# Issuing the first-layer weight loads of a feed-forward stage from ScalarE's DMA queue

**Profile.** How to read it: one execution, slowest core, us unless ns; L and a number is a source line. 1 busy time by engine, 2 the same in 40 slices (tenths; PEclk the granted TensorE clock), 3 DMA queues, 4 the chain that set the end, 5 groups by cost and what they waited for, 6 DMA issues and landing times.

```text
span 3418.5 us, 42660 instructions; the slowest of 8 cores (3407.8 to 3418.5 us)
## 1 busy us (share of the span) xinstructions
PE 2708.2 (79%) x10596; PEld 1111.1 (33%) x10596; DVE 1139.3 (33%) x2114; ACT 1433.1 (42%) x1895; POOL 360.3 (11%) x413
## 2 busy tenths in 40 slices
PE   0288888888888888888889468888787888888887
PEld 0033333333333333333333123333333333333333
DVE  8622122222222222211111343444444353535333
ACT  1156665666557556757779211121212121212121
POOL 4310101001100110010000011010101010100100
PEclk9977877787768767768889668998988898989898
DMA  4321111111012111100000434453636454545343
GB/s 129 93 75 53 32 52 47 53 55 52 29 41 72 50 32 33 27 24 14 12 14 15 102 91 117 131 132 105 166 75 163 105 153 113 145 117 146 96 133 90
DMA packets 343406, 271.89 MB, mean 80 GB/s; under 512 B 278401, under 2 KB 278657, under 8 KB 341122
## 3 DMA queue, kind: packets, MB, share of 16 engines
q1 hardware_dynamic: 316162, 184.60, 20.5%
q0 software_dynamic: 27008, 84.57, 8.4%
HBM read 218.39 MB, written 50.59 MB: 79 GB/s over the span
## 4 chain that ended last, share of the span: by engine, by line
PE 67%; DVE 9%; issue 9%; ACT 6%; POOL 4%; DMA 3%; DVEq 0%; ACTq 0%; POOLq 0%; SPq 0%
PE ps_big L712 15%; PE ps_big L1060 13%; PE ps_big L1039 13%; PE ps_b L653 7%; PE ps_a L653 6%; PE ps_tbf L618 4%; ACT ar L720 3%; POOL ar L889 2%; ACT ar L726 2%; PE ps_tbf L938 2%; PE ps_tbf L505 2%; DMA ar<-x_in 2%; PE ps_tbf L555 2%; PE ps_a L825 2%; POOL ar L609 1%
## 5 line engine op out<-in xcount | busy, mean ns | idle before, releaser
L726 ACT ACTIVATE ar<-ps_big 128x1024 bf16<-128x1024 f32 x896 | 877.6, 1023 | 483.0 <-PE ps_big L712 472.5
L712 PE MATMUL ps_big<-ar,ar 65*128 65x512 bf16 (+3 forms) x2304 | 780.5, 420 | 46.3 <-ACT ar L726 32.3
L1039 PE MATMUL ps_big<-ar,ar 128*128 128x512 bf16 x2048 | 506.8, 412 | 103.1 <-ACT ar L1047 87.4
L1060 PE MATMUL ps_big<-ar,ar 128*128 128x512 bf16 x2048 | 461.2, 387 | 0.7 <-DVE ar L1072 0.4
L653 PE MATMUL ps_b<-ar,ar 128*65 128x512 bf16 (+3 forms) x1280 | 420.5, 414 | 16.6 <-DVE ar L732 16.3
L1047 ACT ACTIVATE ar<-ps_big,b_sb,alpha_sb 128x512 bf16<-128x512 f32 x256 | 197.3, 779 | 463.7 <-PE ps_big L1039 463.5
L653 PE MATMUL ps_a<-ar,ar 128*65 128x512 bf16 (+3 forms) x1024 | 346.0, 425 | 54.3 <-DVE ar L732 54.3
L732 DVE TENSOR_TENSOR ar<-ar,tril 128x128 bf16<-128x128 bf16 x512 | 113.7, 224 | 759.7 <-ACT ar L720 724.0
L712 PEld LDWEIGHTS ps_big<-ar,ar 65*128 65x128 bf16 x2304 | 198.9, 106 | 432.6 <-issue 392.6
L1039 PEld LDWEIGHTS ps_big<-ar,ar 128*128 128x128 bf16 x2048 | 212.3, 105 | 391.0 <-issue 190.8
L1060 PEld LDWEIGHTS ps_big<-ar,ar 128*128 128x128 bf16 x2048 | 202.2, 99 | 255.5 <-issue 26.6
(11 more groups left out here) (120 smaller groups left out, 1782.5 us busy)
## 6 DMA issues: line engine op xcount, KB each, us to landing
ar<-scr_sw1t SPq DMA_DIRECT2D x64, 1024.0 KB, 7.6
ar<-scr_sw2t SPq DMA_DIRECT2D x256, 256.0 KB, 3.2
scr_o<-ar POOLq DMA_DIRECT2D x128, 130.0 KB, 2.3
ar<-x_in SPq DMA_DIRECT2D x32, 512.0 KB, 3.7
ar<-w_in SPq DMA_DIRECT2D x32, 512.0 KB, 4.8
ar<-w_in SPq DMA_DIRECT2D x16, 1024.0 KB, 7.6
ar<-scr_o POOLq DMA_DIRECT2D x16, 1024.0 KB, 9.5
ar<-x_in POOLq DMA_DIRECT2D x8, 2048.0 KB, 13.4
```

Source lines behind the costliest of these rows:

```text
L712: e.matmul(psg[sp2][:, 512 * j + c0:512 * (j + 1)], bufK[hb][0:SLOT, P * kc:P * (kc + 1)], bufQ[hb][0:SLOT, 512 * w + c0:512 * (w + 1)], s ...
L726: er = s.op("act", lambda e, gp=gp, sp2=sp2: e.activation(PT[gp], psg[sp2], AF.Exp), reads=[psg_B[sp2][0], psg_B[sp2][1]], writes=[PT_B[gp]])
L1039: e.matmul(cps[pq], sw1t_sb[par][:, hc % 4, c_, :], xn2_fm[wp][:, c_, :], start=(c_ == 0), stop=(c_ == 7)),
L1060: fgb=fgb, f2=f2: e.matmul(cps[f2], g_ring[:, slot, P * t:P * (t + 1)], sw2t_sb[fgb][:, k, 512 * dh:512 * (dh + 1)], start=(k == 0), stop= ...
```

**Old kernel.**

| what | value |
|---|---|
| time, 3 runs | 3447.84, 3519.54, 3540.04 us (median 3519.54) |
| the profiled execution: time / span of its slowest core | 3420.01 / 3418.5 us |
| TensorE busy | 2708.2 us (79%) |
| ScalarE (ACT) busy | 1433.1 us (42%) |
| VectorE (DVE) busy | 1139.3 us (33%) |
| granted TensorE clock, core 7 | 0.830 of full speed |
| L1039, first-layer matmuls | 506.8 us busy, 103.1 us idle before them |
| L1060, second-layer matmuls | 461.2 us busy, 0.7 us idle before them |
| L1047, gelu | 197.3 us busy, 779 ns each |
| sw1 loads (L1011) | 64 of 1024 KB, median 7.6 us from issue to landing |
| sw2 loads (L1025) | 256 of 256 KB, median 3.2 us from issue to landing |

**Task.**

```python
def reference(x, w1, b1, w2, b2):            # x [8, 4096, 1024], one entry per core
    x = x + layernorm(attention(layernorm(x)))   # 16 heads, q = k = v, causal
    h = einsum('bsd,hd->bsh', layernorm(x), alpha1 * sign(w1)) + b1   # 4096 wide
    h = gelu(h)
    y = einsum('bsh,dh->bsd', h, alpha2 * sign(w2)) + b2
    return x + layernorm(y)
```

**Change tried.** The load of `sw1t_sb` is recorded in ScalarE's program, at the same place of the source, and goes out on ScalarE's DMA queue. What it reads, writes and waits for stays the same.

```diff
         sw1_next[0] += 1
         q = gi % 8
-        s.op("sp", lambda e, q=q, gi=gi: e.dma_start(
+        s.op("act", lambda e, q=q, gi=gi: e.dma_start(
             out=sw1t_sb[gi % 2],
             in_=scr_sw1t[4 * q:4 * q + 4].rearrange("h p c q -> p h c q")),
             reads=[scr1_B[hc] for hc in range(4 * q, 4 * q + 4)],
-            writes=[sw1t_B[gi % 2]], queue="spq")
+            writes=[sw1t_B[gi % 2]], queue="actq")
```

**Predicted.** The prediction took TensorE's sw1 waits in the last feed-forward window as the removable limit: 15.7 + 4 = about 20 us less, 0.6%, with earlier runs at 3448 to 3540 us. It forecast 3495 us, 3415 to 3538 us 8 times in 10.

**After the run.** Run time stayed within half a per cent, down by 0.22%.

The kernel before took 3423.02 us (median of 42 runs) and the changed one 3415.44 us (42 runs): 7.6 us less, ratio 0.9978, 95% interval [0.9968, 0.9988]. The change is a small gain, clear of noise. Some executions of either kernel ran with a lower granted clock on some cores and took longer (the three runs shown ahead of the change have a median of 3519.54 us); the medians here are over all runs, the ratios and intervals over the undisturbed ones alone. Unless another is named, timelines are of core 7, before (span 3418.5 us) and after (span 3410.7 us).

What follows compares the result with a forecast made beforehand.

Steps and rivals of the forecast that it cites:

- the waits for sw1 would go: Feed-forward stage, last window: an earlier sw1 load, some 20 us, removes TensorE's three waits, 15.7 us in sum.
- the sw2 loads had a whole group of slack: Feed-forward stage: sw2 loads then share the DMA engines with sw1, but have a whole group of slack; no cost counted.
- two or three restarts at a lower clock would go too: Last window, TensorE: blocks after sw1 waits take 15.67 us against 13.98; losing these slow restarts may save 3 to 5 us.
- issuing from ScalarE would cost nothing: Feed-forward steady beat: a 0.36 us issue on ScalarE is hidden by its 0.95 us idle before each gelu.
- The rival of 85 us: ScalarE: 64 issues of 1.32 us, all exposed, add 85 us, about 3600 us; slower by over 2% given 0.06.
- the 20 us of its own sum: Whole kernel: 15.7 us of removed sw1 waits plus 4 us of restarts, about 20 us less, 0.6%.

**Why the prediction was right in sign and wrong in size.**

**The main cause.** Moving the first-layer weight (sw1) loads to ScalarE's queue removed about 11 us of waiting for them in the last window, but 9.7 us of waiting for the second-layer weight (sw2) loads took their place. Those load one after another, since all eight of a group write one dependence buffer, and the chain of 32 in the last window, 122.69 us long on core 7, became the next limit at once. With the same change and the eight loads made independent the kernel took 3403.7 us instead of 3415.4 us (ratios to the kernel before 0.9952 and 0.9978). The kernel gained 7.6 us by the times and 5.9 us on the mean of the cores in the traces, and 4.3 us of the latter came from a place that the prediction did not look at, the first 50 us of the feed-forward stage.

**That the waits for sw1 would go: right.** They were 10.1 to 15.7 us by core before (mean 13.3) and 1.6 to 4.2 us after (mean 2.7). The prediction took the 15.7 us of the slowest core as the gain of all; the mean was 2.4 us lower.

**That the sw2 loads had a whole group of slack: wrong, and the step that failed.** The forecast gave each group's loads a whole group of time to spare. But the groups' loads stand behind each other on one engine, each load waits for the last one to land, and the end of this chain is what counts. The trace of the kernel before already shows how close it was, here on core 7:

```profile
3353.64 25.54 SPq L1025 DMA_DIRECT2D ar<-scr_sw2t  x8
...
3371.19 27.99 PE L1060 MATMUL ps_big<-ar,ar 128*128 128x512 bf16 x128
```

Its last sw2 load was issued at 3378.8 and such a load lands in 3.2 us (median), so at about 3382.0; the block that reads it started at 3371.19 + 13.99 = 3385.2, half way through its 27.99 us stretch. That is 3.2 us of slack, and core 7 was one of the better cores: on four of the eight the second-layer matmuls already waited for an sw2 load in the last window, for 0.4 to 1.2 us. Take 15.7 us of waiting away ahead of it and, unless the chain itself gets shorter, no more than about 3 us can come out. It got a little shorter: from its first issue to its last it took 125.8 us before and 122.6 us after, on the mean of the cores. The last stretch gained about 2 us with the whole change, and 3.7 us with all loads but the first two moved.

**That two or three restarts at a lower clock would go too, 3 to 5 us: wrong on balance.** After a long wait a block of 64 matmuls runs slower, and the forecast counted on saving that time. On core 7 two such restarts went and one came. The granted clock of TensorE in the changed kernel, in stretches ahead of, in and behind the stop for sw2 (start and end us, length, busy us of each engine, granted clock, share of DMA time, GB/s):

```profile
3350.00:3364.00 14.00, 14.00 (x66) 6.27 (x64) 4.82 (x7) 0.78 (x1) 0.00 (x0) 1.00 0.37 85
3364.00:3374.60 10.60, 0.19 (x1) 0.02 (x1) 0.69 (x1) 0.00 (x0) 0.00 (x0) 0.62 0.38 87
3374.60:3378.00 3.40, 3.39 (x9) 1.17 (x10) 0.00 (x0) 0.00 (x0) 0.00 (x0) 0.50 0.02 5
3378.00:3391.00 13.00, 12.96 (x56) 5.48 (x55) 8.89 (x16) 0.10 (x1) 0.00 (x0) 0.92 0.00 0
```

Idle for 10.4 us, the engine comes back at 0.50 of full speed, the 1.2 GHz level, and 0.92 on the mean of the next 13 us, so it reaches the 2.4 GHz level only within them; the block costs 16.89 - 13.98 = 2.9 us more. The two restarts before cost 15.67 - 13.98 and 15.66 - 13.98, 3.4 us together.

**That issuing from ScalarE would cost nothing: right.** An issue took 0.37 us there (0.52 at most). ScalarE's gelu behind an issue starts about 0.45 us later, and the 0.95 us of idle time before it covers that. The windows between the first and the last took 1177.2 us against 1176.7 us, with 52 of the moved loads issued in them (core 7), and also 1177.2 us with only the first two loads moved and the rest still on SyncE. So the 0.5 us is not the price of issuing there; where it comes from stays open. The rival of 85 us, every issue as long as SyncE's longest of 1.32 us and none of it hidden, did not show.

**What was not seen: the start of the stage.** Two sw1 loads of 1 MB were issued as soon as the stage began, at 1903.7 us on core 7 and 109 us before their first reader (L1039 at 2012.6), beside the loads of the attention output that VectorE was waiting for. With the two issued later, the first of these attention loads on L791 landed in 8.9 us instead of 14.1, and the time from the last store of attention to the first square root of the stage fell from 53.7 to 49.4 us on the mean of the cores. With only those two loads moved to ScalarE it was 49.4 us, with all but those two moved 53.1 us, and with all loads left on SyncE and those two behind the eight sw2 loads 49.2 us. In these three kernels the L791 load landed in 9.0, 13.6 and 8.9 us. The two parts, 4.3 us here and 2.0 us in the last window, less 0.5 us between, give 5.9 us on the mean of the cores (before rounding); the median times, which go by the slowest core, say 7.6 us.

The Trainium skill, page "DMA: Bandwidth & Descriptors", section "Issuing engines are not separate DMA queues", states that loads started by different engines run on the same 16 DMA engines and interleave, and that spreading them saves only the time of issue. At the start of the stage the traces agree: the start gained the same from a later place in SyncE's own program (49.2 us) as from ScalarE (49.4 us). In the last window they do not: there SyncE's program waited for each sw2 load to land before the sw1 loads behind could go, and leaving that queue took 10.6 us of sw1 waits away, at an issue time of only 0.37 us a load. That the DMA engines are shared shows there too: an sw2 load from SyncE that was under way beside an sw1 load from ScalarE (core 7, issued at 3275.1) landed in 8.5 us instead of the median 3.2.

**The absolute time.** The forecast of 3495 us was hung on a base of three runs with median 3519.54 us, though it lies 24.5 us below that and not the 20 us of its own sum; over 42 runs the kernel before has 3423.02 us. Measured at 3415.44 us, the changed kernel lies just inside the lower edge of the stated range (3415 to 3538 us) for that reason and not because the change did more. That the range holds it is luck.

**What to carry to other kernels.**

Before counting a removed wait as gain, find what would be waited for next at that place and compute its slack from the end of its own chain: here the last load's landing against the start of its reader gave 3.2 us on one core, and nothing on four others, where the forecast assumed a whole group. If loads are late, first ask why the loads ahead of them on the queue are slow: freeing eight loads that waited for one another was worth 14.4 us on the kernel before, about twice the 7.6 us of changing the queue, and made the change of queue nearly needless (ratio 0.9959 without it, 0.9952 with it, with intervals that overlap). And a prefetch issued at the start of a stage is not free when an engine waits for other loads in the same microseconds: here two such loads cost 4.3 us.

**What the runs showed of the hardware that was not expected.**

With the eight sw2 loads independent, their issue is no longer always cheap. The line view of the changed kernel with that edit, core 7, and the landing times:

```profile
L1025 SPq DMA_DIRECT2D ar<-scr_sw2t x256: 359/952/9987, 1904.9 to 3346.2; - x128
...
DMA to landing us min/median/max: 3.3/5.2/16.6
```

One issue took 0.95 us in the median and 9.99 us at most, against 0.36 and 0.58 us in the changed kernel with the loads chained; one load landed in 5.2 us instead of 3.2 us, yet the issues of the last window's 32 loads spanned 98.41 us instead of 122.69. On SyncE, which computes nothing, such an issue delays only further loads. The sw1 issues on ScalarE stayed at 0.37 us (0.52 at most) beside it; whether sw2 loads on ScalarE would block its gelus for that long was not tried.
